# A tokenizer, attention and mixture-of-experts kernel: the last local block's keys and values are projected behind its convolutions

### Which function is being tuned?

```python
pe = conv(pixel_values, conv_w, stride 14)            # patches
red = grid.mean(axis=(3, 5))                          # mean of the nine patches of a block
q = _ln(red, la_ln_q_g, la_ln_q_b) @ la_wq            # one query for each block
kv = _ln(win, la_ln_kv_g, la_ln_kv_b) @ la_wkv        # nine keys and values for each block
attn = softmax(einsum('bhnd,bhnkd->bhnk', q * scale, k_))
agg = einsum('bhnk,bhnkd->bhnd', attn, v_)
local_out = red + agg @ la_proj_w + la_proj_b
...
gkv = _ln(local_out, ga_ln_kv_g, ga_ln_kv_b) @ ga_wkv # global attention of one class token
patch_out = local_out @ mod_w + mod_b                 # four tokens, with the class token five
```

### What does the change do?

For the last block (patches 27 to 35) the transposes of the centred patches for the keys and values take place in steps 32, 35, 37, 38, 39, 40, 41, 42 and 43, where they took place in steps 29 to 37; each projection follows one step later. The centred patches are held in a ring of seven places, where it was three. From the last block's query on, all transposes but those for keys and values go into the first patch bank. The steps of the other projections, of the scores, sums and tokens, of the weight splits and of the warming matmuls are set anew in the tables. Two of four early weight splits move behind the steps. Amount and kind of arithmetic stay the same.

```diff
-    CEN_RING = KV_LAG + 1
+    KV_TURN = [t + KV_LAG for t in range(NT - NP)] + [32, 35] + [NT + 1 + n for n in range(NP - 2)]
+    CEN_RING = 7
...
-        QUERY, SCORE, WEIGH, SUM = 11, 13, 16, 18
-        PROJ_STEP = (21, 30, 39, 47)
+        QUERY_STEP = (11, 20, 29, 39)
+        SCORE_STEP = ((13, 14, 15), (22, 23, 24), (31, 32, 33), (41, 43, 44))
+        WEIGH_STEP = (16, 25, 34, 45)
+        SUM_STEP = (18, 27, 36, 47)
+        PROJ_STEP = (21, 30, 43, 49)
         RED_STEP = (10, 19, 28, 36)
 
-        LOCAL_STEP = (23, 32, 41, 49)
-        MOD_STEP = (24, 33, 42, 50)
-        GKV_STEP = (25, 34, 43, 51)
-        TOKEN_STEP = (26, 35, 43, 51)
-
-
-        QKV_STEP = (38, 40, 45, 52)
-        PAIR_STEP = (47, 48, 51, 56)
-        WARM = {48: 4, 50: 4, 51: 4, 54: 4, 56: 4, 57: 4}
+        LOCAL_STEP = (23, 32, 44, 51)
+        MOD_STEP = (24, 33, 45, 52)
+        GKV_STEP = (25, 34, 46, 53)
+        TOKEN_STEP = (26, 35, 47, 53)
+
+
+        QKV_STEP = (44, 46, 49, 54)
+        PAIR_STEP = (49, 50, 53, 58)
+        WARM = {52: 4, 53: 4, 56: 4, 58: 4, 59: 4}
...
-        SPLIT0 = NT + 2
-        LOW_STEP = (39, 41, 43, 45)
+        SPLIT0 = NT + 6
+        LOW_STEP = (48, 51)
         STEPS = CLASSO + 6
 
+        def kv_turning(s):
+
+            return [t for t in range(NT) if KV_TURN[t] == s]
+
+        def kv_projecting(s):
+
+            return [t for t in range(NT) if KV_TURN[t] == s - 1]
...
+        LATE_TURN = turn_order.index(("query", NW - 1))
+
+        def turn_bank(i):
+
+            return PATCH_BANK[0] if i >= LATE_TURN and turn_order[i][0] != "kv" else TURN_BANK
...
-                if i >= 1:
-                    pe.wait_ge(turn_copied, i)
-                    if turn_order[i - 1][0] == "kv":
-                        pe.wait_ge(turn_lo_done, kv_turns[i])
+                bank = turn_bank(i)
+                users = [n for n in range(i) if turn_bank(n) == bank]
+                if users:
+                    pe.wait_ge(turn_copied, users[-1] + 1)
+                    if turn_order[users[-1]][0] == "kv":
+                        pe.wait_ge(turn_lo_done, kv_turns[users[-1] + 1])
+                elif bank != TURN_BANK:
+                    pe.wait_ge(patch_lo_done, 2 * NT)
...
             def score_products(w, c):
                 n = slice(3 * c, 3 * c + 3)
+                dve.wait_ge(result_copied, copied("kv", NP * w + 3 * c + 2))
```

More of the change, by code:

```diff
@@ L357, in build @@
         CLASSO = GATT + 2
-        SPLIT0 = NT + 2
-        LOW_STEP = (39, 41, 43, 45)
+        SPLIT0 = NT + 6
+        LOW_STEP = (48, 51)
         STEPS = CLASSO + 6
+        def kv_turning(s):
+            return [t for t in range(NT) if KV_TURN[t] == s]
+        def kv_projecting(s):
+            return [t for t in range(NT) if KV_TURN[t] == s - 1]
         def extras(s):
-            found = [("query", w) for w in range(NW) if s == NP * w + QUERY]
+            found = [("query", w) for w in range(NW) if s == QUERY_STEP[w]]
             found += [(kind, w) for kind, steps in (("proj", PROJ_STEP), ("gkv", GKV_STEP), ("mod", MOD_STEP), ("qkv", QKV_STEP))
@@ L377, in build @@
         for s in range(STEPS):
[L378 to L381, removed]
+            turn_order += [("kv", t) for t in kv_turning(s)]
+            result_order += [("kv", t, 0) for t in kv_projecting(s)]
             for kind, w in extras(s - 1):
@@ L613, in copy_turned @@
                     dst = turn_f[:, plain_turns[i] % 3, :]
-                nc.scalar.activation(dst, psum[:, TURN_BANK, 0:C], ACT.Copy).then_inc(turn_copied, 1)
+                nc.scalar.activation(dst, psum[:, turn_bank(i), 0:C], ACT.Copy).then_inc(turn_copied, 1)
             def copy_result(kind, w, part):
@@ L653, in _ @@
                     patch_highs(s)
-                if 0 <= s - KV_LAG < NT:
-                    copy_turned(("kv", s - KV_LAG))
+                for t in kv_turning(s):
+                    copy_turned(("kv", t))
                 if 0 <= s - 1 < NT:
                     copy_centred(s - 1)
-                if 0 <= s - KV_LAG - 1 < NT:
-                    copy_result("kv", s - KV_LAG - 1, 0)
+                for t in kv_projecting(s):
+                    copy_result("kv", t, 0)
                 for kind, w in extras(s - 1):
@@ L668, in _ @@
                 for w in range(NW):
-                    if s == NP * w + SCORE + 2:
+                    if s == SCORE_STEP[w][2]:
                         act.wait_ge(shifted, w + 1)
@@ L681, in _ @@
                     nc.scalar.activation(gscore[:, 2], gscore[:, 1], ACT.Exp).then_inc(exp_done, 1)
-            copy_low(4)
-            copy_low(5)
+            for j in range(len(LOW_STEP), J - 2):
+                copy_low(j)
             act.wait_ge(shifted, NW + 2)
@@ L866, in turn @@
                 for k in range(KC):
-                    last = nc.tensor.transpose(psum[:, TURN_BANK, k * P:(k + 1) * P],
+                    last = nc.tensor.transpose(psum[:, bank, k * P:(k + 1) * P],
                                                src[:, k * P:(k + 1) * P], ident[:])
@@ L933, in _ @@
                     turn_patches(s)
-                if 0 <= s - KV_LAG < NT:
-                    turn(("kv", s - KV_LAG))
+                for t in kv_turning(s):
+                    turn(("kv", t))
                 if 0 <= s - 1 < NT:
                     convolve(s - 1)
-                if 0 <= s - KV_LAG - 1 < NT:
-                    project("kv", s - KV_LAG - 1, 0)
+                for t in kv_projecting(s):
+                    project("kv", t, 0)
                 for kind, w in extras(s - 1):
@@ L1222, in _ @@
                 for w in range(NW):
-                    at = s - NP * w
                     if s == RED_STEP[w]:
@@ L1243, in _ @@
                                                 ).then_inc(redp_done, 1)
-                    if at == SCORE and w < NW - 1:
+                    if s == SCORE_STEP[w][0] and w < NW - 1:
                         pool.wait_ge(result_copied, copied("query", w))
@@ L1254, in _ @@
                                                 ).then_inc(pool_scored, 1)
-                    if at == WEIGH and w < NW - 1:
+                    if s == WEIGH_STEP[w] and w < NW - 1:
                         pool.wait_ge(probs_done, w + 1)
@@ L1268, in _ @@
                         pool.wait_ge(pairs_scored, w)
-                        pool.wait_ge(agg_done, sum(NP * v + SUM + 1 < s for v in range(NW)))
+                        pool.wait_ge(agg_done, sum(SUM_STEP[v] + 1 < s for v in range(NW)))
                         if GATT < s:
@@ L1521, in _ @@
                     split_wkv()
-                if 0 <= s - KV_LAG < NT:
-                    turn_low(s - KV_LAG)
+                for t in kv_turning(s):
+                    turn_low(t)
                 if s == CLASSQ - 1:
@@ L1553, in _ @@
                         reduced_query(w)
-                    if at == SCORE:
+                    if s == SCORE_STEP[w][0]:
                         dve.wait_ge(result_copied, copied("query", w))
@@ L1561, in _ @@
                         score_products(w, 0)
-                    if at == SCORE + 1:
+                    if s == SCORE_STEP[w][1]:
                         score_products(w, 1)
-                    if at == SCORE + 2:
+                    if s == SCORE_STEP[w][2]:
                         score_products(w, 2)
                         softmax_shift(w)
-                    if at == WEIGH:
+                    if s == WEIGH_STEP[w]:
                         softmax_weights(w)
                         weigh_values(w, 0)
-                    if at == WEIGH + 1:
+                    if s == WEIGH_STEP[w] + 1:
                         weigh_values(w, 1)
@@ L1573, in _ @@
                             weigh_values(w, 2)
-                    if at == SUM:
+                    if s == SUM_STEP[w]:
                         sum_values(w, 0)
-                    if at == SUM + 1:
+                    if s == SUM_STEP[w] + 1:
                         sum_values(w, 1)
```

### What does the profiler show before the change?

The page is one execution under the profiler, slowest core; times in us unless marked ns, Lnnn a source line. Parts: engine busy times, 40 slices in busy tenths (PEclk is TensorE's granted clock), DMA queues, the critical chain, the costliest instruction groups (busy, mean ns, idle before and its releaser), DMA issues.

```text
span 388.8 us, 6854 instructions
## 1 busy us (share of the span) xinstructions
PE 344.7 (89%) x2274; PEld 303.8 (78%) x2274; DVE 267.7 (69%) x590; ACT 180.9 (47%) x462; POOL 156.8 (40%) x180
## 2 busy tenths in 40 slices
PE   8999999999799989998987999899999999999400
PEld 8898989987798968886556658799989999989400
DVE  1832255877388564967797689786689999977245
ACT  1655565555356555464563230333346776764100
POOL 3442363555464464435102101527614444432173
PEclk9999999999899999999999999989999999999955
DMA  7970054198960000150030003002373665740033
GB/s 269 413 186 3 0 189 182 35 327 245 364 205 0 2 1 3 27 191 2 0 108 1 3 0 108 2 4 83 108 244 110 187 213 162 249 137 29 27 100 102
DMA packets 31158, 44.89 MB, mean 115 GB/s; under 512 B 3884, under 2 KB 25880, under 8 KB 31128
## 3 DMA queue, kind: packets, MB, share of 16 engines
q1 hardware_dynamic: 30168, 41.88, 32.5%
q0 software_dynamic: 960, 2.62, 2.2%
HBM read 34.02 MB, written 10.49 MB: 114 GB/s over the span
## 4 chain that ended last, share of the span: by engine, by line
PE 40%; issue 21%; DVE 19%; POOL 15%; ACT 3%; DMA 1%; POOLq 0%; DVEq 0%; ACTq 0%
PE psum L914 14%; PE psum L831 14%; POOL w_lo L1291 7%; PE psum L815 4%; PE psum L867 3%; POOL x_rows L1298 3%; POOL att_prod L1315 2%; PE psum L781 2%; POOL rs L1186 1%; DVE att_prod L438 1%; DVE patch_lo L1376 1%; ACT kv L625 1%; PE psum L886 1%; DMA att_prod<-y_rows,row_from 1%; DVE prod L1455 1%
## 5 line engine op out<-in xcount | busy, mean ns | idle before, releaser
L1376 DVE TENSOR_TENSOR patch_lo<-psum,patch_hi 126x384 fp32r<-126x384 f32 x72 | 31.9, 484 | 57.1 <-ACT patch_hi L588 57.1
L831 PE MATMUL psum<-conv_hi,patch_hi 126*128 126x258 f32 x180 | 54.5, 303 | 0.0
L1291 POOL TENSOR_TENSOR w_lo<-w_raw,w_hi 128x512 fp32r<-128x512 f32 x23 | 32.6, 1417 | 49.1 <-ACT w_hi L721 49.1
L1196 POOL TENSOR_TENSOR redsum<-redsum,cen 128x258 f32<-128x258 f32 x32 | 25.1, 785 | 67.3 <-ACT cen L598 67.3
L831 PE MATMUL psum<-conv_hi,patch_lo 126*128 126x258 f32 x180 | 51.5, 286 | 0.0
L831 PE MATMUL psum<-conv_lo,patch_hi 126*128 126x258 f32 x180 | 51.3, 285 | 0.0
L711 ACT ACTIVATE h_f<-psum,cols 128x256 f32<-128x256 f32 x48 | 22.8, 475 | 28.4 <-PE psum L1067 21.6
L831 PEld LDWEIGHTS psum<-conv_hi,patch_hi 126*128 126x128 f32 x180 | 34.6, 192 | 0.1
L831 PEld LDWEIGHTS psum<-conv_lo,patch_hi 126*128 126x128 f32 x180 | 34.7, 193 | 0.0
L831 PEld LDWEIGHTS psum<-conv_hi,patch_lo 126*128 126x128 f32 x180 | 34.5, 192 | 0.0
L625 ACT ACTIVATE kv<-psum 128x512 f32<-128x512 f32 x36 | 21.5, 598 | 23.1 <-PE psum L914 23.1
(11 more groups left out here) (287 smaller groups left out, 973.0 us busy)
## 6 DMA issues: line engine op xcount, KB each, us to landing
w_raw<-in_L_ffn_W_dram SPq DMA_DIRECT2D x14, 1024.0 KB, 5.3
lines<-in_x_dram SPq DMA_DIRECT2D x6, 1764.0 KB, 9.2
x_rows<-zeros SPq DMA_DIRECT2D x1, 3712.0 KB, 17.7
y_rows<-zeros SPq DMA_DIRECT2D x1, 3072.0 KB, 22.7
x_block<-x_rows SPq DMA_DIRECT2D x6, 256.0 KB, 4.3
y_rows<-y_block SPq DMA_DIRECT2D x6, 256.0 KB, 5.8
out_dram<-h SPq DMA_DIRECT2D x5, 128.0 KB, 1.8
conv_raw<-in_L_tok_conv_w_dram SPq DMA_DIRECT2D x1, 588.0 KB, 3.9
```

The costliest lines, as they stand in the source:

```text
L831: last = nc.tensor.matmul(dst, p, w, start=(m == 0), stop=(m == len(passes) - 1))
L1291: nc.gpsimd.tensor_tensor(lo(u), raw, hi(u).bitcast(F32), ALU.subtract).then_inc(pool_lo_done, 1)
L1376: V.tensor_tensor(patch_lo[0:K, t % 2, a:b, :], psum[0:K, PATCH_BANK[(2 * t + g) % 3], 0:(b - a) * P].rearrange("p (k t) -> p k t", t=P), ...
```

### What were the times without the change?

| | before |
|---|---|
| median of 3 runs (lowest to highest) | 390.69 us (390.32 to 391.01) |
| the profiled execution | 390.63 us, its span 388.8 us |
| busy: PE, DVE, ACT, POOL | 344.7, 267.7, 180.9, 156.8 us |
| chain that ended last, by engine | PE 40%, issue 21%, DVE 19%, POOL 15%, ACT 3% |
| its costliest lines | PE L914 14%, PE L831 14% |

### What was expected?

The prediction took TensorE to pace the last local block's convolutions, with VectorE limiting the gain and nearly filling the later softmax. Its terms, -5.6 + 3.8 + 1.6 + 0 to 1, were called about zero: 390.4 us, range 388.0 to 393.0.

### Did it help?

The edit cost 2.4% of the run time.

The changed kernel takes 401.0 us (median of four runs, 398.14 to 401.92), the kernel before 390.85 us in the same comparison: ratio 1.0243, 95% interval 1.0203 to 1.0284. It is slower by 10 us, between 8 and 11 by the interval. The profiled execution has a span of 398.4 us, where it was 388.8.

What follows compares the result with a forecast made beforehand.

Steps and rivals of the forecast that it cites:

- the gain: Last local block's convolution steps: five transpose-and-projection pairs, 8.1 us, leave TensorE; VectorE lets the last convolution end about 5.6 us earlier.
- the stretch behind the convolutions: Last centred patch's copy to last third of scores: eight projections, 13 us, stalls of 3 and 2 us; 3.8 us lost.
- the last block's softmax with the third block's normalisation in it: Scores to end of the last block's sum: the third block's sum, residual, statistics and normalisation fall more here, +1.6 us.
- +0 to 1 us; the third block's token projections and two weight splits, moved later, fall into idle time: At the last block's sum: large token projections may hold TensorE, +0 to 1 us; the other moved work costs nothing.
- The way to the other side: Low-part chain ACT, VectorE, TensorE stalls at each projection, or late splits delay the attention's exponential: 392.5 us; slower had 0.37.

### Why was the prediction wrong?

It said 390.4 us, about zero, from a gain of 5.6 us and losses of the same size. (Its own terms add up to -0.2 to +0.8 us, 390.5 to 391.5; the forecast lies just under that.) Measured is 401.0 us.

**The main cause.** The change takes TensorE's work from a stage where VectorE lets only part of it count, and puts it where the last block's chain waits for TensorE. The convolutions end 5.4 us earlier, and from there to the attention's exponential the kernel takes 13.8 us more, 71.05 against 57.24. Two orders make most of that. On TensorE, the second and third blocks' token projections and weight splits now stand ahead of the last block's projections: with the keys and values put back to their old steps and the new tables kept, the kernel still took 395.8 us against 389.83, 6.0 us more. Moving the third block's token projection alone in the kernel before cost 2.1 us (393.59 against 391.53), a part of it by a lower clock behind TensorE's idle time. On VectorE, the third block's sum stands ahead of the low parts that the late keys and values need: with that sum three steps later the changed kernel took 394.09 us, and the stretch from the last centred patch to the last block's sum fell from 34.86 to 30.33 us. Their gains don't add. With that sum later, the third block's token projection ahead of the last block's sum, and four early splits, the kernel took 393.23 us against 391.53, still 0.5% above the kernel before. There the residual no longer waits (3.19 us from projection to token), but three token projections in a row hold the last block's sum for 6.9 us instead. So the order on TensorE was only moved in that kernel, and no run mends it.

**Right: the gain.** Five pairs of transpose and projection, 8.1 us, leave the convolution stage, and VectorE was to let 5.6 us of it through. Measured 5.38 us (175.17 to 169.79), with VectorE busy 4.86 of 5 us in one stretch of that stage and the chain of waits running over VectorE from 149.7 to 162.6 us, where it ran over TensorE before. The mechanism holds; that the 5.6 came out so close is in part luck, since no sum led to it, and the same point moved by 2 us between profiles with the low clock at another time.

**Right in kind, too small in size: the stretch behind the convolutions.** Two stalls of 3 and 2 us were counted, and 19 us to the last third of the scores, 3.8 us of loss. It took 22.31 us, 6.9 of loss. The stalls came (1.9 us idle from 171.4, and 2.65 us from 175.03), 4.5 us where the sum had 5. What wasn't counted is that behind them the granted clock fell to 0.56 to 0.58 for 4 us. With fillers in the idle time the same projections took 12.10 us where they took 13.79, so the clock is 1.7 of the missing 3.1 us. Another 1.0 us is one more wait, from 187.02, where VectorE makes scores ahead of the next low part, and the last block's query takes TensorE about 1 us between the projections.

**Right in kind: the last block's softmax with the third block's normalisation in it.** 1.6 us was forecast, 0.92 measured. What moved into the stretch is the residual with its statistics (195.09 to 196.37 us in the changed kernel); the normalisation itself was in the stretch before, too (193.55 to 194.87).

**The step that failed: "+0 to 1 us; the third block's token projections and two weight splits, moved later, fall into idle time".** They did not. Part of that time of TensorE was filled with warming matmuls and looked free, but it was a wait of about 1 us at a time between three links of one chain: projection, residual, token. A projection of 4.3 us with a split of 1.1 us behind it doesn't fit into any of them, and TensorE took them in the order of its queue. From the last block's projection to its token it took 7.25 us, before 3.19. TensorE also came to the sum 1.3 us later, behind the second block's token projection and a split. And two more splits before the exponential made the way from the class token's keys to it 8.03 us, before 6.34; with four early splits again it was 6.33. These are 7.1 us; 1.1 came back between the token and the class token's keys, and 6.0 us remain (5.99 from sum to exponential), against 0 to 1.

The way to the other side that the prediction named, stalls of the low-part chain or splits that delay the exponential, came true in part: TensorE stood idle at three of the late transposes, not at each, and the late splits cost 1.7 us. But at 392.5 us, 1.8 us above the kernel before, it was priced at a fifth of what was measured, and TensorE's queue behind the last block's sum had no part in it.

**The rest.** 1.17 us more pass behind the exponential, 157.56 against 156.39. The eight profiles tell it apart. In five of them the granted clock over the 40 us behind the exponential was 0.96 (the kernel before, the same with one token projection later, and the changed one with keys and values early, with fillers, and with the third block's sum later, its projections earlier and four early splits), and the stage took 156.2 to 156.4 us. In the three others it was 0.91 (the changed kernel, the same with the third block's sum later, and with the third block's work in its old steps), and the stage took 157.4 to 157.6. The kernel with fillers has the changed kernel's work there and took 156.3, so these 1.2 us go with the clock of the execution and not with the work.

**Left open.** Whether any set of tables makes the late keys and values pay wasn't found: the best of those tried is 0.5% slower than the kernel before, and none of them left the first two blocks' token projections in their old steps.

### What carries over to other kernels?

Work taken from a full stage is worth only what the next engine there lets through, and where it lands in a chain it can cost its whole length: one projection of 4.3 us put ahead of a residual lengthened that stage by 4.6 us (3.19 to 7.79), some of it by a lower clock. Before work is moved into an engine's idle time, look at that time gap by gap: an engine in order needs each gap to be longer than the piece put into it, and a piece that is too long delays everything behind it. When a producer is moved later, move what stands ahead of its consumer's preparation on the other engines too; here the third block's sum three steps later on VectorE gave back 4.5 us of its stage.

### What did the runs show of the hardware?

TensorE's clock fell after quite short idle times. In the changed kernel two idle stretches of 1.9 and 2.65 us, with 1.8 us of matmuls between them, were followed by granted clocks of 0.58 and 0.56 in the next two stretches of 2 us, and matmuls of 512 columns then started 0.43 us apart (178.51, 178.93, 179.36) where they had started 0.23 us apart (173.71, 173.94, 174.17). These are the two levels, 1.2 and 2.4 GHz: granted 0.50 and 1.00. The Trainium skill, "TensorE: Matmul & The Clock Gate", section "Wait — 56ns, not 53.3ns?", gives 426.7 and 215.7 ns from start to start for back-to-back matmuls of 512 columns at the two levels; the trace agrees at the lower and shows some 15 ns more at the upper.

The same instructions also met the low clock at different times: in 100 to 105 us granted 0.71, 0.68 or 1.00 from profile to profile. It shifts everything behind by some 2 us (the copy of the last centred patch at 175.17 in the kernel before, and at 172.97 in the same kernel with one later step number changed), and only a comparison by stages keeps it out.
